# Attention scores of a language-model block: 32-row tiles in pairs of heads, a ring of three bank pairs, norms from Gram matrices

### Which function is being tuned?

```python
coeff = softmax(coeff_weight[x])                      # 4 numbers per token
h = einsum('bsn,nd->bsd', coeff, bases) * 16 + lang_bias[2] * 0.1
z = layernorm(h)
q, k, v = split(z @ w_qkv, 3)                         # 16 heads of 16
att = where(causal, q @ k.T * 16 ** -0.5, -inf)       # per batch and head, 512 x 512
h = h + (softmax(att) @ v) @ w_proj
z = layernorm(h)
probs = softmax(gelu(z @ rW1 + rb1) @ rW2 + rb2)      # router, best two of four
h = h + sum_e w_e * (gelu(z @ We1[e] + be1[e]) @ We2[e] + be2[e])
```

### What was edited?

S items now take two banks: ten per unit, each with the scores of a pair of heads in its two banks. Keys are held in two copies (`UK[.., side, ..]`) in place of eight: a copy keeps one of the two heads in every group of 32 rows, and a score matmul contracts 32 rows instead of 128, bank i of a pair using row group 2 * half + i. The causal mask is written first in each bank and the scores accumulate on it. T items are laid out the same way, so that a ScalarE pass covers two heads. S and T items draw from one ring of three bank pairs in list order, in place of separate buffers. The norm before attention is a quadratic form with the 4 x 4 Gram matrix of the bases, on VectorE; the second norm is a matmul with the 68 x 68 Gram matrix and a VectorE product and sum. The items CT and H and ScalarE's squares are gone. The order table has new numbers throughout.

```diff
-AT = dict(... M=-11.95, McT=2.43, fold00=3.57, fold10=5.29, fold11=7.19, fold20=15.09, fold21=17.86, w20=30.3, ...)
+AT = dict(... M=-14.62, McT=-4.85, fold00=2.58, fold10=6.62, fold11=9.41, fold20=30.23, fold21=36.25, w20=49.13, ...)
...
-        for k in range(20):
-            put(20 * u + k, "S", u, k)
+        for k in range(10):
+            put(20 * u + 2 * k, "S", u, k)
...
+    ring = [i for i in order if i[0] in ("S", "T")]
+    ring_at = {item: n for n, item in enumerate(ring)}
...
-    UK = [place(f"UK{i}", [P, UH, SEQ], F32R) for i in range(2)]
+    UK = [place(f"UK{i}", [P, 2, SEQ + P], F32R) for i in range(2)]
...
+    PAIRS = (psS[:, 0:2, :], psT[:, 0:2, :], psT[:, 2:4, :])
...
+    def pair_of(item):
+        return PAIRS[ring_at[item] % 3]
+
+    def pair_free(eng, n):
+
+        if n >= 0:
+            kind, u, k = ring[n]
+            if kind == "S":
+                eng.wait_ge(max_done, 10 * u + k + 1)
+            else:
+                eng.wait_ge(exp_done, 12 * u + k + 1)
...
-                    for h in range(UH):
-                        nc.gpsimd.tensor_scalar(UK[b % 2][:, h, :], KTs[:, :], head_mask[:, h:h + 1], 1.0,
+                    for s in range(2):
+                        nc.gpsimd.tensor_scalar(UK[b % 2][:, s, 0:SEQ], KTs[:, :], side_mask[:, s:s + 1], 1.0,
                                                 ALU.mult, ALU.mult).then_inc(keys_ready, 1)
...
-                elif kind == "CT":
-                    pe.wait_ge(coeff_ready, item[1] + 1)
-                    turn(lambda t: CP[:, t, :], P, P).then_inc(misc_written, 1)
-                elif kind == "H":
-
-                    for t in range(2):
-                        c0 = P * (2 * item[2] + t)
-                        last = mm(psM2[:, t, :], CTs[:, c0:c0 + P], Bcr[:, :], start=True, stop=True)
-                    last.then_inc(misc_written, 1)
...
+                elif kind == "H2":
+
+                    if item[1] == 0:
+                        pe.wait_ge(gram2_ready, 1)
+                    for t in range(TB):
+                        last = mm(psM[:, ZF * t:ZF * (t + 1)], ZTs[0:ZF, P * t:P * (t + 1)], gram2[0:ZF, :],
+                                  start=True, stop=True, skip_group_check=True)
+                    last.then_inc(misc_written, 1)
...
+                    pair_free(pe, ring_at[item] - 3)
+                    pair = pair_of(item)
+
+                    for i in range(2):
+                        bank = pair[:, i, :]
+                        if kk in (0, 2):
+                            mm(bank[:, 384:512], ident_b[:, :], neg_mask[:, 0:P], start=True, stop=False,
+                               skip_group_check=True)
...
+                    def score(i, c0, c1, side, qb, keys):
+                        r = slice(32 * (2 * (k // 5) + i), 32 * (2 * (k // 5) + i) + 32)
+                        return mm(pair[:, i, c0:c1], RQ1[g][r, P * qb:P * (qb + 1)], keys(UK[b % 2][r, side, :]),
+                                  start=False, stop=True, skip_group_check=True)
...
                     if kk in (0, 2):
-                        score(ps, h + kk // 2, 3, 512, True)
-                        last = diagonal(ps[:, 384:512])
+                        for i in range(2):
+                            last = score(i, 0, 512, kk // 2, 3, lambda t: t[:, 0:512])
...
                     else:
-                        score(ps[:, 0:256], h, 1, 256, True)
-                        score(ps[:, 256:512], h + 1, 1, 256, False)
...
+                        for side in range(2):
+                            for i in range(2):
+                                last = score(i, 256 * side, 256 * side + 256, side, 1, lambda t: t[:, 0:256])
                     last.then_inc(s_ready, 1)
                 elif kind == "T":
...
+                    def score(i, c0, c1, kb, q0):
+                        r = slice(32 * (2 * (k % 6 // 3) + i), 32 * (2 * (k % 6 // 3) + i) + 32)
+                        return mm(pair[:, i, c0:c1], UK[b % 2][r, k // 6, P * kb:P * (kb + 1)], RQ2[g][r, q0:SEQ],
+                                  start=True, stop=True, skip_group_check=True)
+                    if k % 3 == 0:
+                        for i in range(2):
+                            last = score(i, 0, 512, 0, 0)
+                    elif k % 3 == 1:
+
+                        for i in range(2):
+                            score(i, 256, 512, 3, 256)
+                        for i in range(2):
+                            last = score(i, 0, 384, 1, 128)
...
+                    c0, c1 = ((0, 512), (512, 1024), (1024, PT))[k % 3]
+                    A(PQ[q % 2][:, j:j + 2, c0:c1], pair_of(item)[:, :, 0:c1 - c0], ACT.Exp).then_inc(exp_done, 1)
...
+                    link(v.tensor_tensor(square(0), bc(c.rearrange("p t (n o) -> p t n o", o=1), [P, TB, NB, NB]),
+                                         bc(c.rearrange("p t (o m) -> p t o m", o=1), [P, TB, NB, NB]), ALU.mult))
+                    link(v.tensor_tensor(quad[:, 1, :, :], quad[:, 0, :, :],
+                                         bc(gram[:, :].rearrange("p (o n) -> p o n", o=1), [P, TB, NB * NB]), ALU.mult))
...
+                    v.tensor_reduce(sq[:, :], quad[:, 1, :, :], AX.X, ALU.add).then_inc(quad_ready, 1)
```

More of the change, by code:

```diff
@@ L58 @@
 KB_AT = {0: (0, 512), 1: (512, 896), 2: (1024, 1280), 3: (896, 1024)}
[L64 to L70, removed]
@@ L71 @@
-AT1 = {('ZA1', 3): 102.83, ('rstd2', 0): 92.29, ('zab', 0): 93.06, ('ZA0', 0): 96.25, ('ZA1', 0): 98.55,
[5 rows of a table removed]
[L77 to L80, removed]
[3 rows of a table removed]
-       ('soft', 3): -39.28, ('H0', 1): -29.71, ('rstd', 1): -25.66, ('keys', 1): -25.31, ('KT', 1): -19.14,
[3 rows of a table removed]
+AT = dict(BcT=-67.23, QKV=-57.44, Arep=-54.83, gather1=-50.1, gather2=26.09, gather3=-18.61, more_consts=-13.48,
+          M=-14.62, McT=-4.85, fold00=2.58, fold10=6.62, fold11=9.41, fold20=30.23, fold21=36.25, w20=49.13,
+          soft=-45.98, mix=-44.11, CT=-35.99, H0=-19.85, H1=-23.96, rstd=-30.92, keys=-25.37, KT=-23.79,
+          variants=8.69, QA0=-3.74, QA1=8.11, values=12.83, max=20.38, shift=23.99, T=26.0, PV=38.57, PVstep=2.1,
+          Zs=84.99, ZT=61.52, ZF=69.82, H20=55.22, H21=77.74, rstd2=86.43, zab=93.01, ZA0=116.38, ZA1=100.96,
+          up=199.37, upc=9.03, ups=2.17, logits=10.18, LT=13.52, ex=236.31, down=2.06, comb=3.37, route=3.91,
+          FZ=5.45, w21=5.84, places=8.52)
@@ L90, in step_order @@
+AT1 = {('soft', 0): -61.24, ('mix', 0): -58.26, ('CT', 0): -57.16, ('H0', 0): -57.04, ('H1', 0): -56.97,
+       ('rstd', 0): -56.44, ('keys', 0): -55.01, ('KT', 0): -54.04, ('variants', 0): -51.45, ('QA0', 0): -47.2,
[3 rows of a table added]
+       ('rstd', 1): -25.66, ('keys', 1): -20.35, ('KT', 1): -19.14, ('QA0', 1): -5.82, ('variants', 1): -3.38,
[3 rows of a table added]
+       ('H1', 2): -23.99, ('rstd', 2): -23.78, ('keys', 2): -21.16, ('KT', 2): -18.81, ('variants', 2): -14.16,
[7 rows of a table added]
 def step_order():
@@ L97, in step_order @@
     A = AT
-    put(A["BcT"], "BcT"), put(A["QKV"], "QKV"), put(A["Arep"], "Arep"), put(A["more_consts"], "consts")
+    put(A["BcT"], "BcT"), put(A["BcT"] + 0.1, "G"), put(A["QKV"], "QKV"), put(A["Arep"], "Arep"), put(A["more_consts"], "consts")
     for b in range(1, BATCH):
         put(A[f"gather{b}"], "gather", b)
-    put(A["M"], "M"), put(A["McT"], "McT")
+    put(A["M"], "M"), put(A["McT"], "McT"), put(A["McT"] + 0.1, "G2")
     for f, ch in ((0, 0), (1, 0), (1, 1), (2, 0), (2, 1)):
@@ L107, in a @@
             return 40 * b + AT1.get((name, b), A[name])
-        put(a("soft"), "soft", b), put(a("mix"), "mix", b), put(a("CT"), "CT", b)
-        put(a("H0"), "H", b, 0), put(a("H1"), "H", b, 1), put(a("rstd"), "rstd", b)
+        put(a("soft"), "soft", b), put(a("mix"), "mix", b), put(a("rstd"), "rstd", b)
         put(a("keys"), "keys", b), put(a("KT"), "KT", b)
@@ L114, in step_order @@
         put(a("values"), "values", b)
-        put(a("Zs"), "Zs", b), put(a("ZT"), "ZT", b), put(a("ZF"), "ZF", b), put(a("H20"), "H2", b, 0)
-        put(a("H21"), "H2", b, 1), put(a("rstd2"), "rstd2", b), put(a("zab"), "zab", b)
+        put(a("Zs"), "Zs", b), put(a("ZT"), "ZT", b), put(a("ZF"), "ZF", b), put(a("H20"), "H2", b)
+        put(a("rstd2"), "rstd2", b), put(a("zab"), "zab", b)
         put(a("ZA0"), "ZA", b, 0), put(a("ZA1"), "ZA", b, 1)
     for u in range(UNITS):
-        for k in range(20):
-            put(20 * u + k, "S", u, k)
+        for k in range(10):
+            put(20 * u + 2 * k, "S", u, k)
         put(20 * u + A["max"], "max", u)
@@ L145, in step_order @@
     return [item for _, _, item in sorted(at)]
-MISC = ("BcT", "QKV", "Arep", "CT", "H", "KT", "QA", "M", "McT", "fold", "shift", "ZT", "ZF", "H2", "ZA",
+MISC = ("BcT", "G", "QKV", "Arep", "KT", "QA", "M", "McT", "G2", "fold", "shift", "ZT", "ZF", "H2", "ZA",
         "LT", "FZ", "FH", "places")
@@ L174, in tower_kernel @@
     head_mask_q = place("head_mask_q", [P, UH])
```

(147 more changed lines are left out.)

59 lines of the change are left out of this document (21 added, 38 removed), and 24 rows, old and new, of the table AT1.

### What does the profiler show before the change?

The page is one execution under the profiler, slowest core; times in us unless marked ns, Lnnn a source line. Parts: engine busy times, 40 slices in busy tenths (PEclk is TensorE's granted clock), DMA queues, the critical chain, the costliest instruction groups (busy, mean ns, idle before and its releaser), DMA issues.

```text
span 508.5 us, 8209 instructions
## 1 busy us (share of the span) xinstructions
PE 427.0 (84%) x2886; PEld 317.0 (62%) x2886; DVE 272.2 (54%) x578; ACT 218.6 (43%) x397; POOL 203.2 (40%) x313
## 2 busy tenths in 40 slices
PE   1765737999999999999998979999988999498840
PEld 1532314666666656666555669999877998477840
DVE  5133518866775867676213495666476554155210
ACT  1101202656555655555777642344344554255210
POOL 4068204723623363322340032777344352223640
PEclk9999879999999999999999998999998999599785
DMA  3601223850000000000020000221869336223126
GB/s 65 230 1 23 56 72 88 271 172 3 0 1 1 1 1 2 1 1 1 1 84 1 0 2 9 87 88 47 257 227 291 52 51 145 47 38 77 25 25 185
DMA packets 24410, 34.71 MB, mean 68 GB/s; under 512 B 5913, under 2 KB 19631, under 8 KB 23800
## 3 DMA queue, kind: packets, MB, share of 16 engines
q1 hardware_dynamic: 17048, 20.73, 13.2%
q0 software_dynamic: 7056, 12.74, 11.0%
q10 hardware_dynamic: 272, 0.79, 0.5%
HBM read 19.57 MB, written 15.86 MB: 70 GB/s over the span
## 4 chain that ended last, share of the span: by engine, by line
PE 67%; DVE 9%; DMA 7%; issue 7%; ACT 4%; POOL 2%; SPq 1%; POOLq 1%; ACTq 0%; DVEq 0%
PE psT L784 9%; PE psS L750 9%; PE psV L808 8%; PE psT L913 7%; PE psS L832 4%; PE psM L634 4%; PE psM L647 3%; PE psS L902 3%; DMA stream<-Yo,ids 3%; PE psT L866 3%; PE psT L869 2%; PE psT L868 2%; PE psM L726 2%; DMA raw<-in_L_ffn_We 2%; PE psS L753 2%
## 5 line engine op out<-in xcount | busy, mean ns | idle before, releaser
L1281 DVE TENSOR_REDUCE maxp<-psS 128x4 f32<-128x512 f32 x160 | 105.9, 687 | 42.5 <-PE psS L753 35.1
L553 POOL TENSOR_SCALAR_AFFINE_SELECT PQ<-PQ 128x256 f32<-128x256 f32 x128 | 49.9, 419 | 97.8 <-ACT PQ L1002 79.0
L750 PE MATMUL psS<-UK,RQ 128*128 128x256 f32 (+2 forms) x256 | 82.8, 391 | 3.8 <-DVE maxp L1281 3.8
L913 PE MATMUL psT<-W,hs 128*128 128x256 f32 x528 | 81.2, 298 | 0.0
L1002 ACT ACTIVATE PQ<-psT 128x1024 f32<-128x1024 f32 x64 | 65.4, 1024 | 34.4 <-PE psT L784 34.2
L913 PEld LDWEIGHTS psT<-W,hs 128*128 128x128 f32 x528 | 73.0, 203 | 1.5 <-issue 1.3
L784 PE MATMUL psT<-RQ,UK 128*128 128x256 f32 (+2 forms) x256 | 67.0, 364 | 0.0
L1072 ACT ACTIVATE h<-psS,b1e 128x256 f32<-128x256 f32 x88 | 41.2, 474 | 46.1 <-PE psS L902 42.1
L750 PEld LDWEIGHTS psS<-UK,RQ 128*128 128x128 f32 x256 | 47.8, 196 | 17.7 <-DVE maxp L1281 7.8
L784 PEld LDWEIGHTS psT<-RQ,UK 128*128 128x128 f32 x256 | 41.7, 190 | 23.3 <-issue 9.4
L1430 DVE CAST hs<-h 128x512 fp32r<-128x512 f32 x44 | 23.5, 533 | 55.8 <-ACT h L1072 55.7
(11 more groups left out here) (213 smaller groups left out, 652.6 us busy)
## 6 DMA issues: line engine op xcount, KB each, us to landing
raw<-in_L_ffn_We SPq DMA_DIRECT2D x6, 1024.0 KB, 9.9
expert_rows<-pad SPq DMA_DIRECT2D x6, 832.0 KB, 10.2
xe<-expert_rows POOLq DMA_DIRECT2D x3, 1664.0 KB, 9.7
tile_rows<-expert_rows SPq DMA_DIRECT2D x11, 204.0 KB, 3.1
raw<-in_L_ffn_We POOLq DMA_DIRECT2D x2, 1024.0 KB, 9.2
out<-stream SPq DMA_DIRECT2D x4, 512.0 KB, 5.9
stream<-acc SPq DMA_DIRECT2D x3, 512.0 KB, 3.1
W<-W SPq DMA_DIRECT2D x4, 272.0 KB
```

The costliest lines, as they stand in the source:

```text
L553: nc.gpsimd.affine_select(out=d, in_=d, compare_op=ALU.is_ge, fill=0.0, base=0, pattern=[[0, 2], [1, P]], channel_multiplier=-1).then_inc( ...
L750: mm(cols, RQ1[g][:, P * qb:P * (qb + 1)], UK[b % 2][:, head, 0:width], start=start, stop=False, skip_group_check=True)
L913: done = mm(o, hs[:, b, x, P * k:P * (k + 1)], W2[W2_OF[e]][:, w, b, :], start=(b == 0 and k == 0 and n == 0), stop=(b == EB - 1 and n == ...
L1281: v.tensor_reduce(dst, src, AX.X, ALU.max).then_inc(max_done, 1)
```

### How long did it take before?

| | us |
|---|---|
| median of 3 runs | 510.23 |
| lowest, highest | 509.61, 512.56 |
| profiled execution: span | 508.5 |
| TensorE matmul busy | 427.0 |
| TensorE weight load busy | 317.0 |
| VectorE busy | 272.2 |
| ScalarE busy | 218.6 |
| GpSimd busy | 203.2 |

### What was predicted before the run?

The prediction took TensorE's order of work to bound attention before the change and VectorE to set the pace after it. Its sum was 510 - 36 (attention) - 7 (before attention) = 467 us, stated as 469, range 450 to 491 us.

### Faster or slower?

Run time went down by 8.5%.

| | before | after |
|---|---|---|
| median, us | 510.02 | 468.89 |
| lowest, highest | 509.61, 512.56 | 465.34, 469.35 |
| profiled span, us | 508.5 | 467.6 |
| TensorE matmul busy, us | 427.0 | 396.7 |
| VectorE busy, us | 272.2 | 271.2 |

By the medians the changed kernel takes 41 us less. The ratio of the runs is 0.9155, 95% interval 0.9101 to 0.9209.

What follows compares the result with a forecast made beforehand.

Steps and rivals of the forecast that it cites:

- TensorE bounds attention before: Attention, up to about 264 us: bound by the order of work on TensorE, busy 20.00 us from 120 to 140 us.
- the norms' matmuls cost about 2 us a unit: Attention: Gram-matrix norms take eight wide matmuls and their ScalarE passes out of each batch, about 2 us a unit.
- Two heads on two row groups save 5 to 7 us a unit: Score matmuls in attention: two heads at once on two 32-row groups, 5 to 7 us less a unit.
- Drains where the tile size changes: TensorE in attention: drains between full, 32-row and 32-column tiles, put at 2 us against the savings.
- TensorE would need 17 to 18 us a unit, VectorE near 18, and so VectorE sets the pace: Attention after the change: TensorE 17 to 18 us, VectorE near 18 us a unit, with VectorE setting the pace.
- The forecast of 19 us a unit: Attention after the change: VectorE's near 18 us plus waits from the shared ring, 19 us a unit.
- Seven to eight units by 5 us, 36 us: Attention as a whole: 5 us less over seven to eight units, about 36 us.
- The later fold gives 6 to 8 us before attention: Before attention: second fold placed some 15 steps later, its 12.49 us of weight loading waited for less, 6 to 8 us go.
- The stages behind attention stay: Behind attention: the stages stay as they are.
- The ring adds waits: Attention: a ring shared by S and T in program order adds waits, taking near 18 us to 19 us a unit.

### Why was the prediction right in the time and wrong in its parts?

The time was forecast at 469 us and measured at 468.9. That is in part luck: attention was to give 36 us and gave 24.2, the start was to give 7 us and gave 18.6, and the two errors of about 12 us cancelled.

Most of the gain, some 37 of the 41 us, comes in about equal parts from the new norms with the new order table and from the bank pairs with their ring. The 32-row tiles are not the main cause. With them alone undone (score matmuls over all 128 rows, one after the other), the changed kernel took 473.4 us, so they bring 4.5 of the 41 us (6 by the ratios to the kernel before, 0.9276 and 0.9155). The rest is in two parts of about equal size. The kernel before with the new norms and the new order table took 492.2 us in place of 511.0 in the same comparison: 18.8 us, and its stage up to the first product of the exponentials with the values is shorter by as much. From there to the changed kernel with full rows it is another 18.8 us (492.2 to 473.4; 17.6 by the ratios, 0.9621 and 0.9276): a unit of attention (eight heads of a batch) fell from 23.63 to 21.74 us. This part is several things at once: pairs of banks for S, masks first, T laid out over two heads, GpSimd starting on each exponential as it comes, and the ring of three bank pairs. The pairs need the ring: with full rows and S and T on banks of their own the kernel took 505.2 us.

- **TensorE bounds attention before, since it is busy for 20.00 of 20 us, and the norms' matmuls cost about 2 us a unit there.** Half right. Taken out alone they gave 0.6 us a unit (24.06 to 23.46). One reason is the size, since by the trace they are busy for 1.2 us a unit net of the new ones. The other is that only half of this became time: over four units TensorE was busy for 3.4 us less and idle for 1.0 us more.
- **Two heads on two row groups save 5 to 7 us a unit.** The mechanism is real: a pair of 512-column matmuls takes 0.49 us, 0.71 over full rows, and the score matmuls are busy for 4.2 us a unit less. The size was not: the unit fell by 2.2 us at full clock (21.74 to 19.51). Drains where the tile size changes were put at 2 us a unit, and weight loads of the first pass of scores do sit idle for 1.8 us a unit more. Beside them stood waits that were not counted: weight loads of T waited for VectorE's reductions for 8.2 us from 120 to 200 us, 2.5 with full rows.
- **TensorE would need 17 to 18 us a unit, VectorE near 18, and so VectorE sets the pace.** This is the step that failed. The sum for TensorE gives 17 to 19 by its own terms (24, less 5 to 7, less 2, plus 2). Measured, TensorE was busy for 79.04 of 80 us, 19.3 us a unit, and VectorE for 66.37, 16.2 us a unit. With the columns of the maxima halved, VectorE was busy for 47.0 us in place of 66.4 and a unit fell by only 0.56 us (19.51 to 18.95). VectorE matters where TensorE waits for it to free a bank pair. The forecast of 19 us a unit came near 19.51 by luck, not because the reason held.
- **The granted clock.** The prediction had no term for it. The changed kernel had 0.70 from 60 to 80 us and 0.68 from 100 to 120 us; with full rows the same stretches had 0.92 and 1.00, and the time up to the fifth of the sixteen half units was 4.3 us shorter. So the tiles, which save 11.8 us at full clock (four units by 2.2, and 2.9 up to the router), lose 4.3 of them early in attention, likely to the clock. The other 2.7 us that they seem to lose lie behind the router, where no 32-row tile runs. No run held the clock while it kept the tiles, and what lowered it stays open.
- **Seven to eight units by 5 us, 36 us.** 24.2 us. In the first two units, with half clock for part of them in the changed kernel, only 1.3 us were gained; 18.2 in the four units after them and 4.7 from there to the router.
- **The later fold gives 6 to 8 us before attention.** Right for itself: alone it moved the first product with the values by 6.6 us. But 18.6 us went there in all. The work of the first norm was not counted: the norms alone moved that mark by 5.3 us, and the rest of the order table by some 6.9 more (18.8 - 6.6 - 5.3, if the three add, which was not tried).
- **The stages behind attention stay.** Nearly: they are 1.9 us longer, 243.4 to 245.3, with a granted clock of 0.66 in a stretch of 20 us. The kernel before with the later fold alone was 2.5 us longer there, with the same 0.66.
- **The ring adds waits.** Wrong in sign. Beside it there are waits of T for reductions, but with S and T on banks of their own the kernel with full rows is 31.8 us slower.

So 36 + 7 us was forecast and 24.2 + 18.6 - 1.9 = 40.9 us measured, by the spans. What stays open is how the 18.8 us of pairs, masks first, new T layout and ring divide: none of them was tried alone, and what the pairs give without the ring is seen only together with the single pair for S, in an order made for the ring.

### What carries over to other kernels?

When a change has several parts, check each part's own mark in the timeline (start of the stage, one period of its steady loop, tail), not just the total: a total that fits can be two wrong terms. A busy share near 100% on an engine that works in order doesn't mean that all removed work becomes time; here about half of it did. Before a saving goes into a sum, add up its busy time from the rows: the norms' matmuls were worth 1.2 us a unit there, not 2. When two engines come out within 1 us of each other in the estimate, the one that sets the pace is not known yet. Running two heads at once gave 4.5 us here, while one ring of three bank pairs for two consumers was worth 31.8 over one pair for the one and two for the other, in an order made for the ring.

### What did the runs show of the hardware?

- The granted clock does not follow the busy time of the profile alone. TensorE was busy for 20.00 of 20 us at 1.00 in the kernel before, and at 0.50 for nearly all of attention with score matmuls on one 32-row group at a time (611.6 us). With two row groups it was 1.00 in the steady part of the changed kernel, and 0.50 with 20.00 of 20 us busy from 160 to 180 us when S and T had banks of their own. Matmuls over all 128 rows do not secure it either: 0.66 with 20.00 of 20 us busy, from 300 to 320 us, in the kernel before with its second fold late.
- In the changed kernel the clock fell to 0.50 after TensorE had been idle for 2.16 us near 96 us, and was back at 1.00 by 113 us; with full rows and 1.41 us idle before the same matmul it did not fall. Which of the two differences counts, idle time or rows, is not shown.
- Two matmuls on different row groups overlap: 0.49 us for two of 512 columns, against 0.71 over full rows.
- Going from full tiles to 32-row tiles left 0.2 us of idle weight loading at a switch: 7.5 us before 64 loads, against 0.4 us with full tiles only.
